# One value tile moved into the projections' program, and the second ALiBi group's buffers prepared earlier

**Trace summary.** The page is one execution under the profiler, slowest core; times in us unless marked ns, Lnnn a source line. Parts: engine busy times, 40 slices in busy tenths (PEclk is TensorE's granted clock), DMA queues, the critical chain, the costliest instruction groups (busy, mean ns, idle before and its releaser), DMA issues. The chain is left out here.

```text
span 1547.3 us, 23953 instructions
## 1 busy us (share of the span) xinstructions
PE 1451.9 (94%) x8301; PEld 1021.0 (66%) x8301; DVE 905.1 (58%) x1361; ACT 807.5 (52%) x1731; POOL 533.6 (34%) x495
## 2 busy tenths in 40 slices
PE   5799999999999999999978987999999999999996
PEld 4566776766776776677646864555555548888885
DVE  4345554545554455555567637766666417877877
ACT  3555665555665655566443422556556565433433
POOL 0234444333444333444034134313131013444442
PEclk9799999999999999999989998999999999999999
DMA  5255445344445435434510045443435114000000
GB/s 184 67 44 39 48 50 45 39 49 38 40 47 52 35 47 43 37 47 41 86 55 1 1 55 69 57 55 51 59 45 100 46 43 189 1 1 0 1 28 28
DMA packets 46785, 75.90 MB, mean 49 GB/s; under 512 B 17664, under 2 KB 23296, under 8 KB 45824
## 3 DMA queue, kind: packets, MB, share of 16 engines
q1 hardware_dynamic: 42368, 64.54, 29.2%
q0 software_dynamic: 4352, 10.49, 5.0%
HBM read 42.49 MB, written 2.10 MB: 29 GB/s over the span
## 5 line engine op out<-in xcount | busy, mean ns | idle before, releaser
L737 DVE TENSOR_REDUCE nmax<-sc 128x1 f32<-128x128 f32 (+7 forms) x256 | 192.6, 753 | 150.8 <-PE sc L482 150.8
L1610 ACT ACTIVATE l_probs<-l_banks 128x512 f32<-128x512 f32 (+3 forms) x384 | 171.8, 493 | 134.9 <-PE l_banks L1554 84.3
L1650 DVE TENSOR_REDUCE pm<-l_sm 128x2 f32<-128x1024 f32 (+1 forms) x192 | 179.2, 957 | 102.1 <-PE l_sm L1529 63.8
L665 ACT COPY pt<-tb 128x512 f32<-128x512 f32 (+3 forms) x256 | 129.3, 505 | 198.5 <-PE tb L496 195.4
L657 ACT ACTIVATE probs<-sc,nmax 128x128 f32<-128x128 f32 (+7 forms) x256 | 190.6, 745 | 54.7 <-DVE nmax L737 54.5
L496 PE MATMUL tb<-ident,probs 128*128 128x128 f32 x1152 | 174.1, 276 | 2.8 <-DVE pt L745 1.2
L78 PE MATMUL sc<-k_h,q_h 128*128 128x512 f32 (+4 forms) x384 | 144.8, 377 | 14.4 <-DVE q_l L761 8.4
L1551 PE MATMUL l_banks<-qk_bufs 128*128 128x512 f32 (+3 forms) x384 | 143.9, 417 | 6.7 <-DMA qk_bufs<-mT 3.8
L78 PE MATMUL sc<-k_l,q_h 128*128 128x512 f32 (+4 forms) x384 | 132.0, 344 | 0.0
L78 PE MATMUL sc<-k_h,q_l 128*128 128x512 f32 (+4 forms) x384 | 131.9, 344 | 0.0
L520 PE MATMUL mb<-pt,ckv 128*64 128x512 f32 (+2 forms) x736 | 131.7, 493 | 0.0
(11 more groups left out here) (282 smaller groups left out, 3109.4 us busy)
## 6 DMA issues: line engine op xcount, KB each, us to landing
gated_late<-in_gated SPq DMA_DIRECT2D x11, 768.0 KB, 14.2
wout<-in_w_out SPq DMA_DIRECT2D x16, 512.0 KB, 7.2
late<-late SPq DMA_DIRECT2D x128, 64.0 KB, 2.0
rb<-rT SPq DMA_DIRECT2D x62, 128.0 KB, 8.8
qk_bufs<-late SPq DMA_DIRECT2D x96, 64.0 KB, 6.1
qk_bufs<-late POOLq DMA_DIRECT2D x96, 64.0 KB, 6.6
nope_t<-in_nope_by_dim SPq DMA_DIRECT2D x16, 192.0 KB, 5.6
late<-in_gated SPq DMA_DIRECT2D x3, 768.0 KB, 9.2
```

Of the source, the lines that this page charges most:

```text
L665: act.copy(pt[i // 4][:, e, j0:j0 + nb, (i % 4) * P:(i % 4 + 1) * P], tb[TB[g]][:, 0:nb, :]).then_inc(pt_act, 1)
L737: dve.tensor_reduce(nmax[:, n % 4:n % 4 + 1], row, axes, ALU.max, negate=True).then_inc(negmax, 1)
L1610: act.activation(probs[(NC * g + c) % RING][:, h, 0:w], banks[:, (E_STEPS * g + n) % SLOTS, 0:w], ACT.Exp).then_inc(exped, 1)
L1650: dve.tensor_reduce(pm[g % 2][:, :, s, i, half], slot(("m", g, n))[:, :, 0:w], AX.X, ALU.max, negate=True).then_inc(freed, 1)
```

**Starting point.**

| What | Before |
|---|---|
| Median of 3 runs | 1548.15 us (1544.55 to 1549.65) |
| Profiled execution, own time | 1549.18 us |
| Its span | 1547.3 us |
| TensorE busy | 1451.9 us (94%) |
| VectorE, ScalarE, GpSimd busy | 905.1, 807.5, 533.6 us |
| Mean granted TensorE clock | 0.975 |
| ScalarE's last normalisation in the front stage ends | 904.47 us |
| First exponential matmul of group 0 starts | 941.87 us |
| Last maxima split of group 0 (VectorE) ends | 955.33 us |

**Reference program.**

```python
qkv = jnp.clip(jnp.einsum('bse,de->bsd', x, w_qkv), -8, 8)
q, k, v = jnp.split(qkv, 3, axis=-1)
q, k = _layer_norm(q, q_ln_w, q_ln_b), _layer_norm(k, k_ln_w, k_ln_b)
scores = jnp.einsum('bqhd,bkhd->bhqk', q, k) * 16 ** -0.5
scores = jnp.where(causal, scores + slopes[:, None, None] * rel, -jnp.inf)
attn = jnp.einsum('bhqk,bkhd->bqhd', jax.nn.softmax(scores), v)
x = _layernorm(x + attn.reshape(1, 1024, 512) @ w_out.T)
```

**Patch.** The front stage gains a last piece of work: TensorE projects value tile 7 behind the last key tile, into the first of the four output banks, and VectorE copies it out. The ALiBi stage computes the other seven tiles. Six of them still stand ahead of all maxima units; of the seventh, two steps stand ahead of the first unit and one behind each of the first two. The waits for all value tiles now count seven. On GpSimd, the second group's buffers are zeroed and its bias rows loaded directly behind the first group's value columns; its key moves then wait until the first maxima rows have landed.

```diff
--- before.py
+++ after.py
@@ -1048,6 +1048,13 @@
                     first, rest = split_terms(cols(j), wqkv_h[c], wqkv_l[c])
                     three(pe, po[n % 4][:], first + rest).then_inc(qkv_ps, 1)
 
+                def project_v(j):
+                    pe.wait_ge(wqh, 3 * DK)
+                    pe.wait_ge(wql, 3 * DK)
+                    pe.wait_ge(clip, len(order) - 3)
+                    first, rest = split_terms(cols(j), wqkv_h[2], wqkv_l[2])
+                    three(pe, po[0][:], first + rest).then_inc(qkv_ps, 1)
+
                 for j in range(4):
                     turn_x1(j)
                 down_rank(0)
@@ -1075,6 +1082,7 @@
                     project(n)
                     if n in (1, 3):
                         turn_x2(6 + n // 2)
+                project_v(ST - 1)
 
             @block.scalar
             def _(act):
@@ -1245,6 +1253,8 @@
                     if j < 2:
                         lower_x(6 + j, X2 + 6 + j)
                     nqk.inverse(dve, 2 * j, 2 * j + 2, j)
+                dve.wait_ge(qkv_ps, len(order) + 1)
+                dve.tensor_copy(keep.v[:, ST - 1, :], po[0][:])
 
             @block.gpsimd
             def _(pool):
@@ -1305,6 +1315,7 @@
 M_HALF = 4 * (HG // 2)
 C_HALF = 4
 AHEAD = 4
+V_TILES = ST - 1
 
 
 def chunk_cols(c):
@@ -1327,10 +1338,11 @@
 
 def alibi_order():
 
-    order = [("build", 0, 0), ("build", 0, 1)] + [("v", k, j) for j in range(6) for k in range(DK)]
-    late_v = [("v", k, j) for j in (6, 7) for k in range(DK)]
+    order = [("build", 0, 0), ("build", 0, 1)] + [("v", k, j) for j in range(V_TILES - 1) for k in range(DK)]
+    late_v = [("v", k, V_TILES - 1) for k in range(DK)]
+    order += late_v[0:2]
     for n in range(M_HALF):
-        order += [("m", 0, n), late_v[n]]
+        order += [("m", 0, n)] + late_v[2 + n:3 + n]
     order += [("top", 0, 0), ("m", 0, M_HALF), ("rows", 0, 0)]
     order += [("m", 0, n) for n in range(M_HALF + 1, M_HALF + 5)]
     rest = list(range(M_HALF + 5, NM))
@@ -1466,7 +1478,7 @@
                 sp.wait_ge(low, 1)
                 move(sp, 0, 0, moved)
                 maxima(0, 0)
-                sp.wait_ge(vp, ST)
+                sp.wait_ge(vp, V_TILES)
                 move(sp, 1, 0, moved)
                 maxima(0, 1)
                 for g in range(GROUPS):
@@ -1543,7 +1555,7 @@
                     b, at = g % BUFS, (E_STEPS * g + n) % SLOTS
                     if g == 0 and n == 0:
                         pe.wait_ge(rows_first, ROWS)
-                        pe.wait_ge(v_ev, ST)
+                        pe.wait_ge(v_ev, V_TILES)
                     if n == (0 if g else HG * C_HALF):
                         pe.wait_ge(rows_in, ROWS * (g + 1))
                     from_one(pe, exped, E_STEPS * g + n + 1 - SLOTS)
@@ -1735,16 +1747,17 @@
                     pool.wait_ge(ones, PADS[0] + 2 * u + 1)
                     pool.memset(vx[u][:, :, :, HD1:HD1 + 1], 1.0).then_inc(ones, 1)
                     pool.wait_ge(ones, PADS[0] + 2 * u + 2)
-                pool.wait_ge(v_ev, ST)
+                pool.wait_ge(v_ev, V_TILES)
                 values(0, 0)
                 pool.wait_ge(vx_ok, 1)
-                for b in range(1, BUFS):
-                    pads(b)
-                    load_rows(b)
-                    if b == 1:
-                        move_keys(1)
-                        values(1, 1)
-                        pool.wait_ge(vx_ok, 2)
+                pads(1)
+                load_rows(1)
+                pool.wait_ge(rows_first, ROWS)
+                move_keys(1)
+                values(1, 1)
+                pool.wait_ge(vx_ok, 2)
+                pads(2)
+                load_rows(2)
                 for g in range(GROUPS):
                     if 1 <= g and g + 2 < GROUPS:
                         pool.wait_ge(sE, E_STEPS * g)
```

**After the run.** Change in run time: -0.24%.

The changed kernel takes 1544.65 us (median of 12 runs, 1541.02 to 1546.78) against 1548.75 us before: a ratio of 0.9976, with a 95% interval of 0.9968 to 0.9984. It is faster by 4.1 us in the medians, and by 0.24% in the ratio, where 7.4 us were forecast. The time lies inside the forecast range of 1537 to 1545.5 us, in its slower half.

The account below looks back on a forecast made before the run. The prediction took TensorE to set the time in the third layer, idling in four places around the change. Its terms 1 + 4.9 + 1.5 = 7.4 us gave 1540.8 us, range 1537 to 1545.5.

Parts of the forecast that it names:

- 1 us in the first maxima units: First maxima units: with two value steps instead of eight they become bound by VectorE's reductions; 1 us taken off, an estimate.
- 4.9 us of waiting for the second group's transfers: Second group's first maxima unit: its transfers land 6 us sooner, about when TensorE arrives, removing 4.9 us of waiting.
- 1.5 us of a better clock: Behind the second group's wait, granted clock 0.50 for ten us: without the idle stretch, 1.5 us come back.
- nothing absorbed later: Behind those stretches: nothing later should absorb much of the summed 7.4 us.
- the way to a slower kernel: First maxima rows: 512 KB of bias rows hold them back several us, TensorE and VectorE idle, clock falls: 1550 us; slower 0.04.

**Why the prediction was right in direction and wrong in size.**

The forecast was 1540.8 us, from 1 us in the first maxima units, 4.9 us of waiting for the second group's transfers, and 1.5 us of a better clock, with nothing absorbed later. The kernel took 1544.65 us against 1548.75: a ratio of 0.9976 (0.9968 to 0.9984). A gain of over 0.3% had been given a chance of 0.81, one within 0.3% a chance of 0.15.

Set beside the terms of the forecast, the traces give the gains below. The first stretch starts at ScalarE's last normalisation of the front stage, so that the earlier layers drop out.

| Stretch | Forecast gain us | Gain in the traces us |
|---|---|---|
| Up to the first exponential matmul | 1 | 0.19 |
| From there to the second group's first maxima unit | 4.9 | 4.98 |
| From there to ScalarE's first copy of the first group's products | 1.5 | -0.42 |
| Behind that copy | 0 | -1.0 |
| Sum | 7.4 | 3.7 |

**The main cause was named rightly: TensorE no longer waits for the second group's transfers.** It stood for 4.92 us before that group's first maxima unit; the wait is gone, and the unit starts 6.16 us sooner (953.47 against 959.63), or 5.17 us when the 0.99 us by which the earlier layers differ are taken off.

How the transfers came to be in time is only in part as forecast. The forecast counted GpSimd's side: memsets and bias rows sooner, so key moves sooner. But with all of GpSimd's preparation put behind the first maxima rows, its key moves began 1.3 us later than before, and the kernel still took 1545.53 us (0.9982), with 3.33 of the 4.75 us gained up to the copy. What is left of the change there is the value work moved out of the first maxima units: the maxima rows leave 3.2 us sooner (2.2 us without the difference of the earlier layers), and SyncE's query moves, queued behind them, start as much sooner. The second group needs 2,048 KB, which is 12 to 17 us of transfers at the 123 to 168 GB/s of the kernel before between 944 and 956 us. Preparing the second group's memory and bias rows early as well adds 1.4 us in the traces (4.75 against 3.33); the measured times do not part the two (0.9976 and 0.9982, with intervals that overlap).

The forecast also left out what else was in the queue. In the kernel before, GpSimd issued the third group's bias rows, another 512 KB, from 953.78 on, while the second group's last moves were on their way. By the windows from 940, 1.54 of the second group's 2.1 MB had moved by 952, and 1.09 MB moved in the 8 us after, about twice what that group still needed; its last query move landed 11.3 us after its issue, at 959.6, just when TensorE went on. In the changed kernel the second group's last move had landed by 950.9, ahead of the third group's loads at 951.33. At 160 GB/s those 512 KB are 3.3 us, an estimate of the most that they can have cost; no run moves them alone, so how much of the 4.92 us was theirs stays open.

**Neither part of the change works alone.** What is new in GpSimd's order is one wait, for the first maxima rows, ahead of its key moves. With that alone the time was 1548.92 us (0.9993, no difference). With the value tile moved but the key moves not held back it was 1548.84 us (0.9998, no difference), since the maxima rows then reached TensorE 9.8 us after their issue, against 4.0 us in the kernel before. The 2.8 us of matmuls that moved into an idle stretch are worth next to nothing as such. They do keep the clock up (it was 0.50 from 905.2 to 908.6 before and is not now, and the 16 transposes behind them end 1.3 us sooner, counted from that last normalisation), but then TensorE waits for the first group's transfers anyway (1.53 us after, 1.44 us before), and the first maxima unit comes only 0.22 us sooner.

**A step that failed: 1 us taken off for the first maxima units, and kept.** From the first unit's matmul to the first issue of the maxima rows took 11.67 us before and 9.92 us after, so 1.75 us were gained, more than forecast. But the first exponential matmul came only 0.19 us sooner once the 0.99 us are taken off. The 512 KB of bias rows, issued from 933.34 on, travelled with the maxima rows, which took 5.8 us from issue to use instead of 4.0. With those 512 KB issued behind the maxima rows it was 4.6 us, and the stretch up to the copy was 1.02 us shorter. The forecast had named this as the way to a slower kernel and gave it nothing in the sum: its 1 us was too small for what the units gained, and the 1.8 us that the rows lost were missing.

**The largest miss: 1.5 us counted back from the clock once the idle stretch was gone.** The granted clock is 0.50 from about 955.5 to 965.8 after the change too, though TensorE's longest idle time ahead of it, in the stretch from 950, is 0.94 us. It fell with TensorE busy in only part of the time (2.55 us of the four from 952), with short waits, mostly for VectorE's reductions. Less time at 1.2 GHz (10.2 against 13.7 us) is not less work at it: before, its last 3.2 us lay behind the start of the first group's remaining exponentials (966.90), and now its last 5.4 us do (960.35). From the second group's first unit to ScalarE's first copy of the first group's products took 17.71 us before (959.63 to 977.34) and 18.13 us after (953.47 to 971.60): 0.42 us were lost where 1.5 were counted. Between 900 and 1250 us TensorE spends 23.9 us at 1.2 GHz in either kernel (3.4, 13.7 and 6.8 before; 3.4, 10.2 and 10.2 after).

**That nothing later would absorb much failed by 1 us.** At the last group TensorE waits 2.80 us for its maxima rows in both kernels. In the timelines, first of the kernel before (the wait, and ScalarE's last copy of the stage):

```profile
1235.31 0.50 PE L1551 MATMUL l_banks<-qk_bufs 128*128 128x512 f32 x1 [2.80 <-DMA qk_bufs<-mT]
...
1266.52 0.58 ACT L1617 COPY late<-l_pv 128x512 f32<-128x512 f32 x1 [0.55 <-PE l_pv L1567]
```

and then of the kernel after:

```profile
1229.51 0.79 PE L1563 MATMUL l_banks<-qk_bufs 128*128 128x512 f32 x1 [2.80 <-DMA qk_bufs<-mT]
...
1261.72 0.58 ACT L1629 COPY late<-l_pv 128x512 f32<-128x512 f32 x1 [0.55 <-PE l_pv L1579]
```

The changed kernel's lead is 5.80 us at the wait and 4.80 us at the copy. Around the wait the granted clock is 0.50 for 10.2 us instead of 6.8, and the first matmul behind it takes 0.79 us instead of 0.50. The kernels with the preparation, or the bias rows alone, behind the maxima rows had 6.8 us there, in one profiled execution each, so the value tile's move does not bring the loss by itself; whether all runs of the changed kernel have it stays open.

The sum as the trace has it: 0.99 us of difference ahead of the change, 4.75 us gained up to the first group's copy, 1.0 us given back at the last group, 4.7 us in the spans (1547.3 to 1542.6). The gain without the chance difference is 3.7 us in that execution, and 4.1 us in the medians.

**What to carry to other kernels.**

When a small transfer that everything waits for shares the DMA engines with bulk transfers, issue order is the lever: in this kernel four transfers of 4 KB took 4.0 us alone, 5.8 us beside 512 KB and 9.8 us beside 1.25 MB and more. Find which event opens the queue for the bulk, and not only the engine that issues the last part of it. Look as well at what is issued for the buffer after that: it can share the engines with the tail that everything waits for, as the third group's 512 KB did here. Work moved into an idle stretch pays only if the next wait behind it is not a transfer that stays where it was. And a wait removed need not bring the clock back: here the stretch around it still left TensorE waiting in small pieces, and the clock fell all the same.

**What the runs showed of the hardware.**

- TensorE's clock went to 1.2 GHz with no long idle time ahead of it: in the changed kernel at 955.5, where the longest wait of the matmuls from 950 on was 0.94 us. TensorE had been busy 2.55 us of the four from 952.
- Beside the bulk transfers of GpSimd's and SyncE's queues in the kernel whose key moves were not held back, 4 KB transfers issued at 934.77 were usable only at 944.62. The small ones were not served ahead of the bulk.
